# A graph attention layer on one core: an outer loop written out, and four edits of the setup

## Chip, cores and metric

The kernel runs on one core of a Trainium2 chip. The metric is the device time of one execution in microseconds. The engines are TensorE (PE in the profile, its weight loads PEld), VectorE (DVE), ScalarE (ACT), GpSimd (POOL) and SyncE (SP), which issues the DMAs. They run side by side and are ordered by semaphores only.

## What is computed

One graph attention layer over N = 8,192 nodes with 256 features, H = 8 heads of D = 32, and a dense 8,192 x 8,192 adjacency matrix:

```python
h = jnp.maximum(_layernorm(x, axis=-1), 0.0)
# in the layer (its x is the h above):
h = (x @ W.T).reshape(n, H, D)
s_src = jnp.einsum('nhd,hd->nh', h, a_src)
s_dst = jnp.einsum('nhd,hd->nh', h, a_dst)
attn = s_src[:, None, :] + s_dst[None, :, :] + adj[:, :, None] * We[:, 0] + be
attn = jnp.where((adj > 0)[:, :, None], attn, -jnp.inf)
attn = jax.nn.softmax(jax.nn.leaky_relu(attn, 0.2), axis=1)
h_out = jnp.einsum('ijh,jhd->ihd', attn, h).reshape(n, H * D)
return h_out + x @ Wr.T + br        # and x is added to it outside
```

## The kernel before

**Setup.** The 8,192 nodes are 64 tiles of 128. For each tile t, ScalarE normalises (`normal`), TensorE transposes (`flip_x`), ScalarE copies the transposed tile (`flipped`), TensorE projects it (`project`: W, the attention vectors and Wr), ScalarE copies the projection h (`keep_h`, L564) and VectorE copies the 16 attention logits (L766) and adds the residual (`rest`, L770). Four slots hold the results; SyncE stores both to memory (`store_tile`, L307 and L309), and from tile 4 on a slot is written again only when its store has landed (`hp_stored`, `rs_stored`). TensorE's two output banks let it run two tiles ahead of `keep_h` and `rest`. SyncE issues, in this order: the weights, x in eight loads of 1 MB (L283), two adjacency loads of 1 MB (L288), then the stores tile by tile. VectorE computes the variances for eight tiles at a time, after tiles 4, 12, 20 and so on (L748 to L754), and norms after tiles 2, 10, 18. After every 16 tiles (a quarter) `quarter` makes per-node terms; TensorE turns them, and `split` (L799 to L808) writes them as three bfloat16 parts. GpSimd adds x and a bias per tile (L445) and masks the first two adjacency loads (`penalise` L433, `mask` L437) between tiles 24 and 42.

ScalarE fills `sel`, constant rows that TensorE later multiplies with, in one instruction (L571) between `flipped(0)` and `flipped(1)`. After the last tile, VectorE takes the maximum and the minimum of all logits (L826, L827), makes `ends` from them, does the last `split` and loads eight flags from `w_neg` into registers (L868); they choose, head by head, which of two tables a score reads. GpSimd takes the maximum of `ends` over the partitions (L459). ScalarE loads eight scales into registers (L586).

**Main part.** The output rows are worked in 16 blocks (NIB) of 512; in a block, 64 tiles of 128 neighbours are 64 rounds. A round: TensorE transposes the masked adjacency tile into a bank V (`prepare`, L1120), ScalarE makes two tables of it (`keep`, L591 and L592), TensorE adds each head's row term to the bank (`add_row`, L1133), VectorE makes eight scores of 128 x 512 (`score`, L882), ScalarE takes the exponential of two tiles at once with bias `shift` (`exp`, L599), and TensorE sums numerators (L1145) and denominators (L1150). GpSimd adds pairs of exponentials for the denominators (L481) and masks the next adjacency load. The heads of three neighbouring tiles overlap: in round i VectorE scores heads of tiles i, i-1 and i-2, so round 0 of the kernel has 3 scores and round 1 has 6. Scores need no `shift`; exponentials do. `find_shift` (L842 to L863, 16 small steps of VectorE) runs after round 1, and ScalarE waits for it in its first `round_pair`, behind `keep(1)` and before `keep(2)`.

**Order of the code.** In each engine a block is the first octet (8 rounds) written out, with what is left of the block before (its sums are turned, scaled and stored), and then a `Fori` loop over the other seven octets. The blocks come from `over_blocks` (L254): block 0, a `Fori` of seven turns with two blocks in its body (an odd and an even one), and block 15. So each engine's code has bodies for four blocks. In the loop's bodies the block number is a register, and the semaphore waits are against register values. Line 892 takes the denominators of the finished block, once per block from block 1 on; in the last of all it stands behind the rounds.

## Time and profile before

| | |
|---|---|
| median of 3 runs | 5870.17 us (5869.69 to 5870.79) |
| the profiled execution | 5868.21 us |
| its span in the profile | 5866.4 us, mean granted clock 0.993 |
| TensorE busy | 5766.3 us, 98% |
| VectorE busy | 5618.2 us, 96% |
| ScalarE busy | 5427.2 us, 93% |
| GpSimd busy | 5449.3 us, 93% |

The profile is one execution. Its times are in microseconds from the start of the span; an instruction has its line in the kernel, what it writes and reads by name, and its idle time before it with what ended that time. "issue" stands for idle time in which the engine waited for nothing that the profile shows. The granted clock is the share of full speed that TensorE was given; 0.5 is 1.2 GHz and 1.0 is 2.4 GHz.

### The profile page before, as it was taken

The page shows a single profiled execution, that of the slowest core. Times are in us where ns is not written, and L with a number is a line of the kernel's source. Part 1 is how long each engine was busy: PE and PEld are TensorE (multiplying, and loading weights), DVE is VectorE, ACT ScalarE, POOL GpSimd, SP SyncE. Part 2 cuts the span into 40 slices and gives each one's busy share as a digit, 9 for nine tenths or more (in the row PEclk, how much of TensorE's full clock was granted, in tenths as well). Part 3 has the DMA queues.
Part 4 walks back from the last instruction along what each step waited for, and adds up shares of the span by engine and source line. Part 5 has one row for each costly group of instructions (what it writes and reads, how often), then busy time and mean ns, then how long its engine had stood idle before and what let it go on. Part 6 is the DMA issues. An engine that isn't in the chain of part 4 may idle for free. (4 is left out here: it accounts for less than half of the span.)

```text
span 5866.4 us, 183105 instructions
## 1 busy us (share of the span) xinstructions
PE 5766.3 (98%) x66462; PEld 2147.6 (37%) x66463; DVE 5618.2 (96%) x8681; ACT 5427.2 (93%) x6404; POOL 5449.3 (93%) x1183
## 2 busy tenths in 40 slices
PE   7899999999999999999999999999999999999998
PEld 6333333333333333333333333333333333333333
DVE  5799999999999999999999999999999999999998
ACT  5799999999999999999999999999999999999998
POOL 4699999989999999999999999999999999999997
PEclk9899999999999999999999999999999999999999
DMA  5222222222222222222222222222222222222221
GB/s 180 82 71 80 76 79 76 78 76 78 83 70 78 78 76 84 71 83 74 73 86 76 77 77 72 83 78 75 79 83 71 76 77 76 85 73 73 86 76 58
DMA packets 337405, 466.39 MB, mean 80 GB/s; under 512 B 30848, under 2 KB 204032, under 8 KB 337152
## 3 DMA queue, kind: packets, MB, share of 16 engines
q1 hardware_dynamic: 337152, 463.03, 26.9%
q8 instruction: 158, 2.59, 0.2%
q14 instruction: 95, 0.78, 0.0%
HBM read 436.22 MB, written 26.74 MB: 79 GB/s over the span
## 5 line engine op out<-in xcount | busy, mean ns | idle before, releaser
L882 DVE SCALAR_TENSOR_TENSOR ps<-bank,table,work 128x512 f32<-128x512 f32 x8192 | 5494.0, 744 | 143.0 <-PE bank L1133 68.3
L599 ACT ACTIVATE ps<-ps,shift 128x1024 f32<-128x1024 f32 x4096 | 4438.2, 1147 | 298.1 <-DVE ps L882 296.3
L1133 PE MATMUL bank<-drow,sel 128*32 128x512 bf16 x32768 | 2591.0, 381 | 51.1 <-issue 19.9
L481 POOL TENSOR_TENSOR work<-ps 128x2048 f32<-128x2048 f32 (+1 forms) x512 | 2354.1, 4598 | 253.0 <-ACT ps L599 233.0
L1145 PE MATMUL bank<-ps,table 128*32 128x512 f32 x16384 | 2148.8, 593 | 0.0
L433 POOL TENSOR_SCALAR pen<-raw 128x2048 f32<-128x2048 f32 x257 | 1822.0, 7090 | 32.8 <-DMA raw<-in_adj_dram 9.8
L1133 PEld LDWEIGHTS bank<-drow,sel 128*32 128x32 bf16 x32768 | 824.8, 96 | 2388.3 <-DVE ps L882 1381.7
L437 POOL TENSOR_TENSOR raw<-raw,pen 128x2048 f32<-128x2048 f32 x257 | 1184.4, 4609 | 0.0
L1150 PE MATMUL bank<-ps,unit_col 128*8 128x512 f32 x8320 | 1138.4, 593 | 0.2 <-PEq L1283 0.2
L1120 PE MATMUL bank<-eye,raw 128*128 128x128 f32 x4100 | 675.4, 287 | 0.0
L1145 PEld LDWEIGHTS bank<-ps,table 128*32 128x32 f32 x16384 | 501.5, 110 | 367.9 <-issue 21.9
L1120 PEld LDWEIGHTS bank<-eye,raw 128*128 128x128 f32 x4100 | 431.4, 141 | 542.8 <-issue 355.1
L591 ACT ACTIVATE work<-bank 128x512 f32<-128x512 f32 x1025 | 595.4, 581 | 15.6 <-PE bank L1120 12.9
L592 ACT ACTIVATE work<-bank 128x512 f32<-128x512 f32 x1025 | 604.7, 590 | 0.0
L1150 PE MATMUL bank<-work,unit_col 128*8 128x512 f32 x4032 | 527.8, 592 | 0.0
L1150 PEld LDWEIGHTS bank<-ps,unit_col 128*8 128x8 f32 x8320 | 218.7, 90 | 229.3 <-issue 4.3
L1150 PEld LDWEIGHTS bank<-work,unit_col 128*8 128x8 f32 x4032 | 102.0, 90 | 116.1 <-issue 1.2
L445 POOL TENSOR_TENSOR work<-ps,work 128x256 f32<-128x256 f32 x64 | 46.5, 737 | 81.5 <-DVE result L770 81.2
L564 ACT ACTIVATE resid<-bank 128x256 f32<-128x256 f32 x64 | 24.6, 385 | 68.5 <-PE bank L1091 68.5
L1088 PE MATMUL bank<-work 128*128 128x256 f32 x256 | 69.9, 397 | 12.7 <-DVE result L770 7.7
L766 DVE COPY logits<-bank 128x16 f32<-128x16 f32 x64 | 13.4, 244 | 70.8 <-PE bank L1091 70.8
L1091 PE MATMUL bank<-work 128*128 128x272 f32 x256 | 70.8, 400 | 0.0
(115 smaller groups left out, 503.8 us busy)
## 6 DMA issues: line engine op xcount, KB each, us to landing
raw<-in_adj_dram SPq DMA_DIRECT2D x257, 1024.0 KB, 5.3
table<-table_dram SPq DMA_DIRECT2D x512, 272.0 KB
ps<-in_x_dram SPq DMA_DIRECT2D x8, 1024.0 KB, 12.1
table_dram<-resid SPq DMA_DIRECT2D x64, 128.0 KB, 1.8
resid_dram<-result SPq DMA_DIRECT2D x64, 128.0 KB, 1.8
sel<-col_dram SPq DMA_DIRECT2D x512, 12.0 KB
resid<-resid_dram SPq DMA_DIRECT2D x16, 512.0 KB, 4.9
out_dram<-result SPq DMA_DIRECT2D x16, 512.0 KB, 4.0
```

The source lines that it names most:

```text
L433: gp.tensor_scalar(pen[:, :, :], raw[:, s], 0.0, -BIG, ALU.is_le, ALU.mult).then_inc(pen_ready, 4)
L437: gp.tensor_tensor(raw[:, s], raw[:, s], pen[:, :, :], ALU.add).then_inc(masked, 4)
L481: gp.tensor_tensor(dsum[:, s % 2, lo - 4:hi - 4, :], ps[:, lo:hi, 2 * v, :], ps[:, lo:hi, 2 * v + 1, :], ALU.add).then_inc(paired, 2)
L591: nc.scalar.activation(tbl[:, at, 0, :], V[at][:, :], ACT.Copy, scale=-SLOPE / (1.0 - SLOPE))
L592: nc.scalar.activation(tbl[:, at, 1, :], V[at][:, :], ACT.Abs, scale=1.0 / (1.0 - SLOPE))\
L599: nc.scalar.activation(two, two, ACT.Exp, bias=shift[:, h:h + 1], scale=scales[h]).then_inc(p_ready, 1)
L882: v.scalar_tensor_tensor(ps[:, PLACE[h], 2 * v_half + at % 2, :], V[at % 4][:, :], table[:, at // 2, at % 2, C + h:C + h + 1], tbl[:, at % ...
L1091: ins = mm(projB[t % 2][:, 0:C + 2 * H], hnT[:, t % 4, c, :], wall[:, c, C:], start=(c == 0), stop=(c == CK - 1))
L1120: ins = mm(bank[:, c * P:(c + 1) * P], raw[:, at // 4, c, at % 4 * P:(at % 4 + 1) * P], eye[:, :], start=(c == 0), stop=False, is_transpos ...
L1133: ins = mm(V[at % 4][cols, :], sel[:, at // 2, at % 2, h, cols], drow[:, half, :], start=False, stop=False, skip_group_check=True)
L1145: return mm(NUM[m // G][g:g + D, :], table[:, at, j, h * D:(h + 1) * D], ps[:, m, 2 * v + j, :], start=fresh, stop=False, skip_group_check ...
L1150: return mm(DEN[g * D:g * D + H, :], unit_col[:, H - 1 - m:2 * H - 1 - m], what, start=fresh, stop=False, skip_group_check=True)
```

## The change

The loop over pairs of blocks becomes a Python loop, so each engine has 16 block bodies and the block number is a constant in each; the loops over seven octets stay. In the setup: `sel` is filled in four instructions, after `keep_h` of tiles 4, 9, 14 and 19; the maximum and minimum are taken quarter by quarter at the end of `quarter` and joined after the last; the eight flags are loaded after tiles 2, 5, 8, ... 23; an exponential on one column comes after ScalarE's last `keep_h`, ahead of its register loads; `find_shift` runs after round 0; ScalarE's `keep(2)` comes before its wait for the shift.

```diff
         def over_blocks(eng, block):
             block(0, 0, first=True)
-            with eng.Fori(0, (NIB - 2) // 2) as two:
-                block(two * 2 + 1, 1)
-                block(two * 2 + 2, 0)
-            block(NIB - 1, 1)
+            for ib in range(1, NIB):
+                block(ib, ib % 2)
...
-                    sp.wait_ge(sel_ready, 1)
+                    sp.wait_ge(sel_ready, 4)
...
-            act.wait_ge(pick_step, 4)
-            nc.scalar.activation(sel[:, :, :, :, :].rearrange("p s n h j -> p (s n) h j"),
-                                 step_pick[:, :].unsqueeze(1).unsqueeze(3).to_broadcast([P, 8, H, P]),
-                                 ACT.Copy).then_inc(sel_ready, 1)
+            def fill_sel(k):
+                act.wait_ge(pick_step, 4)
+                nc.scalar.activation(sel[:, k], step_pick[:, :].unsqueeze(1).unsqueeze(3).to_broadcast([P, 2, H, P]),
+                                     ACT.Copy).then_inc(sel_ready, 1)
             for t in range(T):
...
                 keep_h(t)
+                if t % 5 == 4 and t // 5 < 4:
+                    fill_sel(t // 5)
+            nc.scalar.activation(warm[:, :], rstd[:, 0:1], ACT.Exp, scale=0.0)
             scales = []
...
                 if first:
+                    keep(r + 2, (2 * s + 2) % 4)
                     act.wait_ge(shift_ready, 1)
...
                     exp(r, 8, 0, v)
-                    keep(r + 2, (2 * s + 2) % 4)
+                    if not first:
+                        keep(r + 2, (2 * s + 2) % 4)
...
                  .then_inc(quarter_ready, 1)
+                by_head = logits[:, :, tiles, :].rearrange("p m t h -> p m h t")
+                v.tensor_reduce(part_high[:, :, g].rearrange("p (m h) -> p m h", m=2), by_head, AX.X, ALU.max)
+                v.tensor_reduce(part_low[:, :, g].rearrange("p (m h) -> p m h", m=2), by_head, AX.X, ALU.min)\
+                 .then_inc(range_part, 1)
...
+                if t % 3 == 2 and len(which) < H:
+                    which.append(v.value_load(w_neg[0:1, len(which):len(which) + 1], min_val=0, max_val=1))
...
-            by_head = logits[:, :, :, :].rearrange("p m t h -> p m h t")
-            v.tensor_reduce(highest[:, :].rearrange("p (m h) -> p m h", m=2), by_head, AX.X, ALU.max)
-            v.tensor_reduce(lowest[:, :].rearrange("p (m h) -> p m h", m=2), by_head, AX.X, ALU.min)\
-             .then_inc(range_ready, 1)
+            dve.wait_ge(range_part, NQ)
+            v.tensor_reduce(highest[:, :], part_high[:, :, :], AX.X, ALU.max)
+            v.tensor_reduce(lowest[:, :], part_low[:, :, :], AX.X, ALU.min).then_inc(range_ready, 1)
...
-            which = [v.value_load(w_neg[0:1, h:h + 1], min_val=0, max_val=1) for h in range(H)]
...
-                    if first and i == 1:
+                    if first and i == 0:
                         find_shift()
```

## Rows read from the trace of the kernel before

**Rows 1.** Windows: stretch and its us; busy PE, PEld, DVE, ACT, POOL; clock, DMA, GB/s.
```profile
959.30:1002.75 43.45, 43.45 (x516) 15.68 (x512) 42.89 (x65) 41.46 (x49) 41.96 (x14) 1.00 0.27 76
1242.50:1248.00 5.50, 5.44 (x36) 1.81 (x40) 2.54 (x4) 2.24 (x3) 5.42 (x3) 0.50 0.03 6
```

**Rows 2.** Timeline (start, us, instruction) of VectorE: line 892 of blocks 1, 2, 3, 14, 15.
```profile
561.99 0.28 DVE L892 TENSOR_REDUCE den<-bank 128x32 f32<-128x128 f32 x1
912.89 0.28 DVE L892 TENSOR_REDUCE den<-bank 128x32 f32<-128x128 f32 x1
1270.36 0.28 DVE L892 TENSOR_REDUCE den<-bank 128x32 f32<-128x128 f32 x1
...
5155.57 0.28 DVE L892 TENSOR_REDUCE den<-bank 128x32 f32<-128x128 f32 x1
5506.55 0.28 DVE L892 TENSOR_REDUCE den<-bank 128x32 f32<-128x128 f32 x1
```

**Rows 3.** TensorE's waits from 215 to 5840 (total, times, longest); timeline at 1242.
```profile
PE bank L1133 <- issue: 19.9, 6, 3.6
...
1242.56 0.62 PE L1133 MATMUL bank<-drow,sel 128*32 128x512 bf16 x4 [3.45 <-issue]
```

**Rows 4.** Page, part 3: a DMA queue, packets, MB, share.
```profile
q8 instruction: 158, 2.59, 0.2%
```

**Rows 5.** Timeline of ScalarE and VectorE in the first projections; in brackets idle before.
```profile
21.20 7.02 ACT L571 ACTIVATE sel<-step_pick 128x8192 bf16<-128x8192 f32 x1
...
32.46 0.17 DVE L766 COPY logits<-bank 128x16 f32<-128x16 f32 x1 [7.57 <-PE bank L1091]
...
39.08 0.39 ACT L564 ACTIVATE resid<-bank 128x256 f32<-128x256 f32 x1 [0.85 <-PE bank L1091]
...
39.09 0.17 DVE L766 COPY logits<-bank 128x16 f32<-128x16 f32 x1 [1.49 <-PE bank L1091]
...
42.78 0.17 DVE L754 TENSOR_SCALAR work<-work 128x8 f32<-128x8 f32 x1
...
45.56 0.17 DVE L766 COPY logits<-bank 128x16 f32<-128x16 f32 x1 [1.79 <-PE bank L1091]
```

**Rows 6.** Line 307 from 28 to 31 us: the first store, issue and landing.
```profile
L307 SPq DMA_DIRECT2D table_dram<-resid x1: 793/793/793, 29.3 to 29.3; - x1
...
DMA to landing us min/median/max: 9.3/9.3/9.3
```

**Rows 7.** Timeline from the last projection to the first score, three engines.
```profile
169.58 0.42 DVE L770 TENSOR_TENSOR result<-bank,work 128x256 f32<-128x256 f32 x1
...
171.56 1.99 DVE L826 TENSOR_REDUCE highest<-logits 128x16 f32<-128x1024 f32 x1
...
177.70 0.29 DVE L808 CAST q_split<-q_mid 128x256 bf16<-128x256 f32 x1
...
183.75 0.75 DVE L882 SCALAR_TENSOR_TENSOR ps<-bank,table,work 128x512 f32<-128x512 f32 x1 [5.75 <-issue]
...
173.78 0.40 PE L1133 MATMUL bank<-drow,sel 128*32 128x512 bf16 x4 [1.64 <-ACT work L592]
```

**Rows 8.** Line 868: ns min/median/max, first and last start.
```profile
L868 DVEq TENSOR_LOAD <-w_neg x8: 298/348/760, 177.7 to 182.9; - x8
```

**Rows 9.** Timeline of the first rounds: VectorE, ScalarE, GpSimd.
```profile
187.93 0.75 DVE L882 SCALAR_TENSOR_TENSOR ps<-bank,table,work 128x512 f32<-128x512 f32 x1 [0.25 <-DVEq L912]
...
195.11 0.16 DVE L863 SCALAR_TENSOR_TENSOR shift<-high_n,high_p 128x8 f32<-128x8 f32 x1
199.79 0.75 DVE L882 SCALAR_TENSOR_TENSOR ps<-bank,table,work 128x512 f32<-128x512 f32 x1 [4.53 <-PE bank L1133]
...
195.38 1.28 ACT L599 ACT_TABLE_LOAD   x1 [19.49 <-DVE shift L863]
...
176.03 0.46 POOL L459 PARTITION_ALL_REDUCE ends_all<-ends  x1 [13.01 <-DVE ends L833]
```

**Rows 10.** Timeline: GpSimd's first mask step, and VectorE beside it.
```profile
74.25 7.14 POOL L433 TENSOR_SCALAR pen<-raw 128x2048 f32<-128x2048 f32 x1
...
76.48 4.94 DVE L754 TENSOR_SCALAR work<-work 128x8 f32<-128x8 f32 x1
```

More of the change, by code:

```diff
@@ L98, in gat_layer @@
         lowest = sb("lowest", [P, 2 * H])
+        part_high = sb("part_high", [P, 2 * H, NQ])
+        part_low = sb("part_low", [P, 2 * H, NQ])
+        warm = sb("warm", [P, 1])
         slope_t = sb("slope_t", [P, H])
@@ L198, in gat_layer @@
         quarter_stored = sem("quarter_stored")
+        range_part = sem("range_part")
         range_ready = sem("range_ready")
@@ L808, in split @@
                 v.tensor_copy(q_split[:, 2, :], q_mid[:, :]).then_inc(quarter_split, 1)
+            which = []
             variance(0)
```

## The prediction

> **What bounds the kernel now.** I read the windows first, then one recurring row of each row block, then the waits of TensorE, then the opening 210 us engine by engine. In an octet (8 of the 1,024 tile rounds) of the steady loop TensorE is busy 43.45 of 43.45 us and VectorE 42.89 [rows 1]. So only stretches in which TensorE stops, runs at its lower clock, or has not begun can give time back. There are two kinds.
>
> The first kind is regular. The reduction of line 892 runs once a block, at the same place in it. From block 1 to 2 it takes 350.90 us and from 14 to 15 350.98, but from 2 to 3 357.47 [rows 2]. Blocks 1 and 2 are the two halves of the body of the loop over pairs; block 3 is its second turn. From block 2 to block 14 lie 12 blocks and six turns: 5155.57 - 912.89 = 4242.68 us, against 12 x 350.90 = 4210.8. The six turns cost 31.9 us, 5.3 each. TensorE shows why: it stands still six times, 19.9 us in all, waiting for nothing that the profile shows (issue), the first time for 3.45 us until 1242.56 [rows 3]. After it TensorE runs at half the granted clock (0.50 from 1242.5 to 1248, 1.2 instead of 2.4 GHz) [rows 1], which is the remaining 12 us. Instruction packets say what is awaited: queue 8 brings 158 in the run [rows 4], about ten to a block, and would need several times that if each of the 128 octets were brought anew. So the inner loop runs from what the engine holds, and the jump back to a body two blocks long goes to code it no longer holds.
>
> The second kind is the start: from the end of the projections (170.0) to the first score of round 2 (199.79) VectorE makes nine scores [rows 7, 9].
>
> **The outer loop written out.** The 14 blocks in it become straight code; nothing is added to a block, and the waits that held a register now hold numbers. In the trace a block entered straight (1 to 2, 14 to 15) costs 350.9 whether its numbers come from a register (2) or are constant (15) [rows 2], so the steady part gains nothing and the six turns go: **-31.9 us**. Bounds: the 19.9 us of standstill alone, if the clock fell for another reason, and 39.4, six of the first turn's 357.47 - 350.90. What is late next at a block's start is what is late in blocks 2, 4, 6 today, and that is in the 350.9.
>
> The Trainium skill, "Runtime: NRT & Kernel Launch", section "Instruction fetch mechanics", says that a taken branch out of a two-page window waits for a fetch, and that a page holds 256 instructions. Taken literally that would also stop TensorE at every turn of the inner loop, over 1,000 instructions long (the octet holds 516 matmuls and 512 weight loads); the trace shows a busy 43.45 us there, so it disagrees for TensorE. The page's other figure, 2,048 instructions for TensorE, agrees. By that figure, too, the sum stays -31.9.
>
> **Constant rows (`sel`) in four pieces.** Today one ScalarE instruction of 7.02 us at 21.20 holds up tile 1, whose logits come at 32.46 after VectorE idles 7.57 us [rows 5]. It looks like 7 us to gain; I book none. Tile 4's copy may not overwrite its slot before the store of tile 0 has landed. That store was issued at 29.3 and took 9.3 us [rows 6], behind the x and adjacency loads: it landed at 38.6, and tile 4 was copied at 39.08 [rows 5]. The loads don't move, so tile 4 can come at most 0.5 us earlier, and behind its residual VectorE has a variance step until 42.9, and tile 7 waits for the residual behind that [rows 5]. Meanwhile there are new costs:
> - After tile 4's copy ScalarE does a piece (7.02/4 = 1.75 us) before it flips tile 6. TensorE, with tiles 0 to 5 done about 34.5, waits from then to about 41.1, and comes back at the lower clock. Tiles 6 and 7 need 2 x 2.0 us at full clock. With 3 to 6.5 us at half speed (5.5 shown after the loop's standstill [rows 1]) tile 7 is done at about 47.5 instead of 45.6: +2.0, bounds 0 and +2.7.
> - The pieces after tiles 9 and 14 exceed ScalarE's idle 0.85 us per tile [rows 5] and the slack of the flip by about 0.4 each: +0.9. The last one, after tile 19, lies before a standstill that is there anyway: GpSimd's mask step of 7.14 us holds VectorE's 8-column instruction for 4.94 [rows 10].
>
> **Ranges by quarters.** Two reductions of 1.99 us (1,024 columns; one is shown) leave the path after the last tile [rows 7]. By columns a quarter costs 0.50 each, 1.0 for both; then two over 64 columns at 0.15 each. Left on the path: the last quarter's 1.0, the joining 0.3 and the semaphore steps, 0.2 (an estimate): 1.5 instead of 3.9 (two such reductions overlap by 0.1), **-2.4**. The first three quarters add 1.0 each to VectorE in tiles where it idles 1.5 of 2.0 us; 0 for each, but the second lies by GpSimd's other mask step, so I take +0.5, bounds 0 and +2. There the Trainium skill, "SBUF — State Buffer", section "Who interferes with whom", speaks for less: on trn2 a reduction never contends with GpSimd for the shared port. By it the +0.5 would be 0.
>
> **Registers.** The eight loads of `w_neg` take 298 to 760 ns each [rows 8]; with their register steps, 0.7 each, they fill the 5.75 us between 178.0 and 183.75 in which VectorE does nothing [rows 7]. Placed one to every third tile they sit in the 1.5 us of idle: **-5.7**, added 0 (if that cover failed, 0.7 at each of eight tiles). What is late next is the first row, which TensorE finished by 174.2 [rows 7], so VectorE starts directly after the split: in the old time frame 177.99 - 2.4 = 175.6, that is 8.15 earlier than 183.75.
>
> **Shift one round earlier, keep ahead of it, table load early.** Today: three scores of round 0, six of round 1 from 187.93, then 16 shift steps of 8 columns (1.9 us), ScalarE's table load (1.28 us from 195.38, after waiting 19.49 for the shift), an exp, and only then the tables of tile 2; round 2 starts at 199.79, 16.0 after the first score [rows 9]. Now: three scores (3.9 us, the start of round 0 to its end at 187.7), shift (1.9), while TensorE prepares tiles and ScalarE makes the tables of tile 2; then round 1's scores with their gaps of today, 0.65 or 1.0 each (4.0 to the last start), and round 2's first 0.7 after: 0.1 + 3.9 + 1.9 + 4.0 + 0.7 = 10.6. **-5.4**, bounds -3 and -8. The maximum over partitions (0.46 from 176.03 [rows 9]) is done long before either way. The early table load stands beside the register loads that ScalarE has before its first table today: 0. TensorE works little through all of this and starts round 2 at its lower clock; I let that stretch move along, 0.
>
> **Sum.** -31.9 + (2.0 + 0.9 + 0.5) - 8.15 - 5.4 = -42.0 us. Against the profiled execution, 5868.21 us with a span of 5866.4: a span of 5824.4 and 5826.2. That execution lies 1.96 below the median of 5870.17; the forecast for the median is 5828.
>
> **Rivals.**
> - The seven microseconds of `sel` are real: the stores are not what tile 4 waits for, or the loads end earlier with them. For it: tile 1 is visibly 6 us late. Against: the landing at 38.6. It would give -31.9 - 6 + 1.5 - 13.5 = -50: 5820.
> - The start gives little: TensorE's low clock stretches rounds 0 and 1, or GpSimd's first pair sums hold round 3, and the pieces cost their upper bound. -31.9 + 5 - 8 = -35: 5835.
> - The change doesn't do what it says for the loop: code that comes straight is also awaited at a block's entry, now that 16 bodies differ, so the 5.3 us stay at six places or move to others. Against: blocks 1 and 2, first entered straight, show none. Only the start's 10 are left: 5860.
> - Slower: the inner loop of a written-out block lies badly in the engine's instruction store, so that its own turns wait. The trace shows four bodies, all good; the new kernel has sixteen, VectorE's and ScalarE's among them. A bad body costs six turns of 5.3 = 32 us. One leaves 5860; it decides from two on (42/32 = 1.3): 5892.
>
> **Chances.** Forecast 0.70 (5822 to 5833), larger start gain 0.10, little from the start 0.12, loop standstill stays 0.03, one bad body 0.02, two or more 0.03. A difference under 0.2% (11.7 us) can't be told from none. The cases at 5860 (10 us faster) count as same: faster 0.92, same 0.05, slower 0.03. The range, 5816 to 5842, takes in the first three cases with the bounds of the start (+4 to -22) and of the loop, and leaves out about one in ten.
>
> **What would show it.** Line 892's row every 350.9 us throughout and no "issue" wait of TensorE over 1 us; if one stays, the loop step is wrong. Tile 4's copy at 38.6 to 39.1 with a wait of ScalarE of several us before it; tile 7 at 46 to 48; the last tile 2 to 4 us later than 169.5. If tile 4 comes at 33, the store step is wrong. VectorE's first score directly behind the split without an issue gap, about 5.6 us after the last residual sum; the first score of round 2 about 10.6 after that. Steady octets of 43.45; any longer ones point to the instruction store.

## The result, and the profile after

The changed kernel took 5826.80 us (median, 5825.30 to 5827.59), the kernel before beside it 5869.93 (5869.07 to 5871.49): a ratio of 0.9925, with a 95% interval of 0.9915 to 0.9936. The forecast was 5828. The profiled execution took 5827.3 us with a span of 5825.5, 40.9 less than the 5866.4 of before; 42.0 had been predicted.

The page after; the first lines are the span and the busy time of each engine, the last a queue that brings instructions (packets, MB, share):

```profile
span 5825.5 us, 179655 instructions
PE 5756.7 (99%) x66463; PEld 2146.2 (37%) x66463; DVE 5614.4 (96%) x8689; ACT 5417.3 (93%) x6408; POOL 5451.5 (94%) x1183
...
q8 instruction: 141, 2.31, 0.2%
```

Queue 8 brings 141 packets instead of 158 [rows 4], though the code is longer.

The loop. The rows that answer to [rows 2], the timeline of VectorE at the denominators of blocks 1, 2, 3, 14 and 15, and to [rows 3], all waits of TensorE from 215 to 5800 us (total, times, longest):

```profile
553.74 0.28 DVE L906 TENSOR_REDUCE den<-bank 128x32 f32<-128x128 f32 x1
904.79 0.28 DVE L906 TENSOR_REDUCE den<-bank 128x32 f32<-128x128 f32 x1
1255.85 0.28 DVE L906 TENSOR_REDUCE den<-bank 128x32 f32<-128x128 f32 x1
...
5117.39 0.28 DVE L906 TENSOR_REDUCE den<-bank 128x32 f32<-128x128 f32 x1
5468.44 0.28 DVE L906 TENSOR_REDUCE den<-bank 128x32 f32<-128x128 f32 x1
```
```profile
PE bank L1147 <- DVE ps L896: 11.6, 31, 0.5
PE bank L1164 <- PEq L1297: 0.2, 1, 0.2
```

From block 2 to 3 it takes 351.06 us instead of 357.47, and the line of 19.9 us against "issue" is gone. But from block 1 to 2, where nothing stood still before, it takes 351.05 instead of 350.90.

The start. Timeline of ScalarE and VectorE in the first projections, the rows that answer to [rows 5], and one window there (stretch, its us, busy PE, PEld, DVE, ACT, POOL, clock, DMA share, GB/s):

```profile
38.23 0.38 ACT L566 ACTIVATE resid<-bank 128x256 f32<-128x256 f32 x1 [8.27 <-DMA table_dram<-resid]
38.51 1.90 ACT L576 ACTIVATE sel<-step_pick 128x2048 bf16<-128x2048 f32 x1
...
42.29 0.17 DVE L776 COPY logits<-bank 128x16 f32<-128x16 f32 x1
...
47.49 0.17 DVE L776 COPY logits<-bank 128x16 f32<-128x16 f32 x1 [2.33 <-PE bank L1105]
```
```profile
36.00:46.00 10.00, 5.27 (x13) 4.16 (x14) 4.67 (x22) 5.23 (x10) 2.18 (x3) 0.50 0.52 176
```

Tile 4's copy comes at 38.23 after 8.27 us of waiting for the store, the piece of `sel` sits behind it, TensorE has the granted clock 0.50, and tile 7's logits come at 47.49 (45.56 before). From the last projection on, the rows that answer to [rows 7, 9]: VectorE, then ScalarE's table load.

```profile
175.19 0.17 DVE L776 COPY logits<-bank 128x16 f32<-128x16 f32 x1 [1.28 <-PE bank L1105]
...
177.27 0.61 DVE L803 TENSOR_REDUCE part_high<-logits 128x16 f32<-128x256 f32 x1
177.80 0.60 DVE L804 TENSOR_REDUCE part_low<-logits 128x16 f32<-128x256 f32 x1
...
181.23 0.75 DVE L896 SCALAR_TENSOR_TENSOR ps<-bank,table,work 128x512 f32<-128x512 f32 x1
...
186.84 0.16 DVE L879 SCALAR_TENSOR_TENSOR shift<-high_n,high_p 128x8 f32<-128x8 f32 x1
190.59 2.07 DVE L896 SCALAR_TENSOR_TENSOR ps<-bank,table,work 128x512 f32<-128x512 f32 x3 [0.25 <-DVEq L926]
...
175.60 1.28 ACT L590 ACT_TABLE_LOAD   x1
```

The first score starts directly behind the last part of the split, with no idle time against its name (5.75 us of "issue" before). The third score of the group at 190.59 is the first of round 2 (it starts at 191.91).

The span as stages, each from timelines of VectorE, in us:

| stage | before | after | difference | predicted |
|---|---|---|---|---|
| span's start to tile 5's logits | 42.86 | 42.29 | -0.6 | -0.5 to 0 |
| tile 5 to tile 7 | 2.70 | 5.20 | +2.5 | +2.0 |
| tile 7 to the last tile, 63 | 123.92 | 127.71 | +3.8 | +1.4 |
| last tile to the first score | 14.26 | 6.03 | -8.2 | -8.15 |
| first score to round 2's first | 16.05 | 10.69 | -5.4 | -5.4 |
| on to score 57 | 34.22 | 33.79 | -0.4 | 0 |
| score 57 to the last score | 5606.79 | 5576.99 | -29.8 | -31.9 |
| last score to the end | 25.61 | 22.76 | -2.9 | 0 |

The first stage hangs on when the store of tile 0 lands: tile 5's logits follow it by 4.1 us in every kernel but the one before, where it is 4.3. With the adjacency loads ahead of it, that landing lay between 38.1 and 41.2 us in executions whose code up to there differs little. So spans of single executions move by up to 3 us without a cause in the edit, and the comparisons below are made by stage.

Two stages among the projections move too. In kernels with the same setup edits (`setup_only`, `fours` and `two_octets` below, and this one) tile 5 to tile 7 takes 4.5 to 5.5 us and tile 7 to the last tile 126.2 to 127.7. A difference below 1.5 us in them shows nothing in a single pair of executions; where it matters, they are taken apart further.

### The profile page after: what moved, and what is told of

It is laid out like the page before. It is cut to its first block and busy times, and to the rows that moved or that the text cites. A ratio compares the mean times of both kernels' runs of the same rounds, so it can differ in the third digit from the quotient of the medians.

```text
span 5825.5 us, 179655 instructions
## 1 busy us (share of the span) xinstructions
PE 5756.7 (99%) x66463; PEld 2146.2 (37%) x66463; DVE 5614.4 (96%) x8689; ACT 5417.3 (93%) x6408; POOL 5451.5 (94%) x1183
## 5 line engine op out<-in xcount | busy, mean ns | idle before, releaser
L1134 PE MATMUL bank<-eye,raw 128*128 128x128 f32 x4100 | 673.2, 287 | 0.0
L1134 PEld LDWEIGHTS bank<-eye,raw 128*128 128x128 f32 x4100 | 430.0, 141 | 544.0 <-issue 345.5
```

Of the source, the lines that this page charges most:

```text
L1134: ins = mm(bank[:, c * P:(c + 1) * P], raw[:, at // 4, c, at % 4 * P:(at % 4 + 1) * P], eye[:, :], start=(c == 0), stop=False, is_transpos ...
```

## Experiments

All kernels compute the whole reference. Where one execution is given, only its stages are compared.

### The loop alone

`loop_only`: the kernel before, with the outer loop written out and nothing else.

```diff
-            with eng.Fori(0, (NIB - 2) // 2) as two:
-                block(two * 2 + 1, 1)
-                block(two * 2 + 2, 0)
-            block(NIB - 1, 1)
+            for ib in range(1, NIB):
+                block(ib, ib % 2)
```

> The kernel before with the loop over row blocks written out and no other edit. If the six turns of the loop are what it costs, line 892 comes every 350.9 to 351.1 us in all blocks, TensorE has no issue wait over 1 us, and the time is 5870 less 30 to 32 (5838 to 5840). The setup stays as it was: first score about 184, first score of round 2 about 200. If code that comes straight is also awaited, standstills of 3 us remain and the gain is under 20. A side question: whether a block whose number is a constant takes 0.14 us more than one whose number is a register, as the trace of the changed kernel suggests (351.05 against 350.91).

Measured: 5839.49 us (5838.74 to 5839.84) against 5870.35, ratio 0.9949 (0.9932 to 0.9966). Its waits of TensorE have one row left, and no "issue":

```profile
PE bank L1131 <- DVE ps L880: 11.3, 30, 0.5
```

Score 57 to the last score is 5577.03 (5606.79 before), and every step of the denominators' row is 351.05 or 351.06. The stages of the start from tile 5 to score 57 are those of before to 0.02 us. So the loop's part is separate from the setup's, and the 0.14 us per block come with the loop's.

### The setup alone

`setup_only`: the changed kernel with the loop over pairs put back (the diff above, reversed).

> The changed kernel with its loop over pairs of row blocks put back. If the two parts add up, it has the changed kernel's start (last tile's residual 175 to 176, first score of round 2 at 191 to 192) and the six turns of 5.3 us: 5870 less 8 to 11 (5859 to 5862). If the loop hid part of the start's gain, it would be within 3 us of 5870.

Measured: 5862.45 us (5859.52 to 5864.03), ratio 0.9986 (0.9977 to 0.9996). The standstill is back:

```profile
PE bank L1149 <- issue: 19.7, 6, 3.4
```

The denominators' steps are 350.92 where a block is entered straight and 355.8 to 356.2 at the six turns. The setup edits alone are thus worth 8 us and the loop alone 31; both together give 43, 4 more than the sum. About 2 of these are the last stage: it is 2.9 us shorter in the changed kernel, but only 0.7 shorter in `loop_only` and 0.4 in `setup_only`. For the other 2 the runs show no cause in the edits.

### Fewer turns: four blocks to a body

`fours`: the changed kernel with three turns over four blocks, then three blocks written out.

```diff
-            for ib in range(1, NIB):
-                block(ib, ib % 2)
+            with eng.Fori(0, 3) as four:
+                block(four * 4 + 1, 1)
+                block(four * 4 + 2, 0)
+                block(four * 4 + 3, 1)
+                block(four * 4 + 4, 0)
+            for ib in range(13, NIB):
+                block(ib, ib % 2)
```

> The changed kernel with row blocks 1 to 12 in a loop of three turns of four blocks and 13 to 15 written out: two jumps back instead of none or six. If the price is that of a jump to code no longer held, two steps of line 906 are longer by 5 to 6.6 us (into blocks 5 and 9), all others are 350.9 to 351.1, and the span is 5825.5 + 11 = 5836 to 5837. If it were the price of a block number in a register, twelve blocks would be longer by 2.6 each.

Measured: 5837.06 us. Waits of TensorE, and VectorE's denominators of blocks 3, 5, 8, 9, 14 and 15:

```profile
PE bank L1152 <- issue: 6.7, 2, 3.5
```
```profile
1257.97 0.28 DVE L911 TENSOR_REDUCE den<-bank 128x32 f32<-128x128 f32 x1
...
1964.90 0.28 DVE L911 TENSOR_REDUCE den<-bank 128x32 f32<-128x128 f32 x1
...
3017.65 0.28 DVE L911 TENSOR_REDUCE den<-bank 128x32 f32<-128x128 f32 x1
3372.25 0.28 DVE L911 TENSOR_REDUCE den<-bank 128x32 f32<-128x128 f32 x1
...
5127.04 0.28 DVE L911 TENSOR_REDUCE den<-bank 128x32 f32<-128x128 f32 x1
5478.09 0.28 DVE L911 TENSOR_REDUCE den<-bank 128x32 f32<-128x128 f32 x1
```

Two jumps back, two standstills, 6.7 us in all. The first costs 706.93 - 2 x 350.92 = 5.1 us (block 3 to 5), the second 354.60 - 350.92 = 3.7 (8 to 9), less than the 5 that were expected. The windows behind the two standstills (stretch, its us, busy PE, PEld, DVE, ACT, POOL, clock, DMA share, GB/s) tell why:

```profile
1938.32:1943.32 5.00, 5.00 (x40) 1.62 (x44) 2.91 (x4) 2.23 (x3) 4.92 (x2) 0.66 0.04 10
3347.37:3352.37 5.00, 5.00 (x60) 1.95 (x64) 4.06 (x6) 2.69 (x4) 4.92 (x2) 1.00 0.05 13
```

Behind the second, TensorE kept the granted clock 1.00, and the jump costs little more than its standstill of 3.5 us. Behind the first the clock fell for 3.4 us and the jump costs 1.9 us more than its standstill of 3.2. So the two parts of the price, standing still and running slowly after it, are seen one by one. The kernel before has the third case: at its first turn the clock was 0.50 for 6.8 us, and the step is 6.6 us longer than 350.91; its other five turns cost 4.7 to 5.2.

Blocks that hold the number in a register step by 350.92, the ones written out with a constant at the end by 351.05. In this one kernel both prices stand side by side: 3.7 and 5.1 us for a jump, 0.14 for a constant. Why a constant costs 0.14 us isn't shown; the runs only tie it to blocks whose number is one.

### Two octets to a turn of TensorE's inner loop

`two_octets`: the changed kernel, with only TensorE's inner loop altered: three turns of two octets and one octet written out, instead of seven turns of one. Other engines keep seven turns.

```diff
-                with pe.Fori(1, OCTS) as o:
-                    for s in range(4):
-                        two_rounds(ib * T + o * 8 + 2 * s, s, half, sums_plain, half, half)
+                with pe.Fori(0, 3) as w:
+                    for s in range(4):
+                        two_rounds(ib * T + w * 16 + 8 + 2 * s, s, half, sums_plain, half, half)
+                    for s in range(4):
+                        two_rounds(ib * T + w * 16 + 16 + 2 * s, s, half, sums_plain, half, half)
+                for s in range(4):
+                    two_rounds(ib * T + 56 + 2 * s, s, half, sums_plain, half, half)
```

> The changed kernel; on TensorE alone the loop over seven octets becomes three turns of two octets and one octet written out, about 2,200 instructions a turn where it was 1,100. If TensorE keeps about 2,000 instructions, its two jumps back per block now go to code that it no longer holds: 32 jumps of 5.1 to 5.3 us, 5825.5 + 165 = 5985 to 5995, and about twice the packets on queue 8. If a jump inside a block is free whatever the body's length, the span stays at 5825 to 5827.

Measured: 5992.14 us, 165 more than the changed kernel, with fewer jumps of TensorE than it. The instruction queue on the page, and TensorE's waits:

```profile
q8 instruction: 613, 10.04, 0.7%
```
```profile
PE bank L1147 <- issue: 103.9, 38, 4.1
```

Two turns in each of 16 blocks jump back to code that was brought before: 32 jumps. The 38 waits are six more than that, and two others, together 4.9 us, stand at L1134: each of these eight is a second stop about 3 us behind a first. From score 57 to the last it takes 5741.1 - 5577.0 = 164 us more, 5.1 for each jump. Packets go from 141 to 613, where twice as many had been expected. The body of one octet (516 matmuls and 512 weight loads, [rows 1]) costs nothing at its turn; at every turn of the body of twice that TensorE stands still and packets come. This is the loop's argument tested where nothing else changes: the standstill depends on how much code lies between the jump and its target.

The Trainium skill, "Runtime: NRT & Kernel Launch", section "Instruction fetch mechanics", gives TensorE room for 2,048 instructions; the two bodies, 1,028 and 2,056 matmuls and weight loads, lie on either side of it, so this agrees. The section's two-page window does not: by it the turn of the smaller body would stall too.

### One fill of `sel`

`sel_whole`: the changed kernel with `sel` filled in one instruction between the first two flips, as before.

```diff
+            act.wait_ge(pick_step, 4)
+            nc.scalar.activation(sel[:, :, :, :, :].rearrange("p s n h j -> p (s n) h j"),
+                                 step_pick[:, :].unsqueeze(1).unsqueeze(3).to_broadcast([P, 8, H, P]),
+                                 ACT.Copy).then_inc(sel_ready, 4)
...
                 keep_h(t)
-                if t % 5 == 4 and t // 5 < 4:
-                    fill_sel(t // 5)
```

> The changed kernel with the constant rows filled again by one instruction before tile 1. If the store of tile 0 is what tile 4 waits for, nothing is lost before tile 5: tile 1 comes 6 us later, tile 5 as before. Then the pieces' cost goes: 2.7 us from tile 5's to tile 7's logits (4.5 to 5.5 with pieces), 125 from tile 7's to the last one's (126.2 to 127.7 with pieces, 123.9 before), so the last tile is 3 to 4 us earlier (171 to 173) and the span 5821 to 5823. If the whole fill really holds the projections by 7 us, the last tile comes at 179 to 182 and the span is 5829 to 5832.

Measured: 5825.13 us. ScalarE's fill and its copy of tile 4:

```profile
19.22 7.02 ACT L573 ACTIVATE sel<-step_pick 128x8192 bf16<-128x8192 f32 x1
...
39.57 0.38 ACT L566 ACTIVATE resid<-bank 128x256 f32<-128x256 f32 x1 [4.20 <-DMA table_dram<-resid]
```

ScalarE waits for the store in both kernels, 4.20 us here and 8.27 in pieces: the 7 us fill is paid mostly out of this wait. Tile 4's logits come 5.4 us later (36.24 and 30.81), tile 5's still 4.1 us behind the store. Tile 5 to 7 takes 2.70 us instead of 5.20 (46.33 - 43.63), tile 7 to 63 126.65 instead of 127.71. By this pair splitting the fill cost 3.6 us; it gained none. Of the 3.6 only 0.6, from tile 9 to 14, repeats in every kernel. In the kernels with a piece behind tile 4's copy, tile 5 to 7 takes 4.1 to 5.5 us, so that part is 1.4 to 2.8.

### All pieces inside the wait

`sel_in_gap`: the four pieces ahead of tile 4's copy, where ScalarE waits.

```diff
+                if t == 4:
+                    for k in range(4):
+                        fill_sel(k)
                 keep_h(t)
-                if t % 5 == 4 and t // 5 < 4:
-                    fill_sel(t // 5)
```

> The changed kernel with all four pieces of the constant rows ahead of tile 4's copy, where ScalarE idles 8.3 us for the store. By the store theory they are hidden there: TensorE resumes 1.8 us earlier, tile 5 to tile 7 takes 3 to 4 us, and the last tile comes 2 to 3.5 us earlier than in the changed kernel (172 to 173.5); span 5822 to 5823.5. If the pieces cost nothing where they are, the span stays at 5825.5.

Measured: 5826.67 us. ScalarE:

```profile
31.62 7.29 ACT L576 ACTIVATE sel<-step_pick 128x2048 bf16<-128x2048 f32 x4
...
40.58 0.38 ACT L566 ACTIVATE resid<-bank 128x256 f32<-128x256 f32 x1 [1.66 <-DMA table_dram<-resid]
```

The pieces fit, and 1.66 us of the wait remain. By stages tile 5 to 7 is 2.83 and tile 7 to 63 127.01, 3.1 us less than after; the time is not shorter because this execution's store landed at 40.5 instead of 38.1. The span of 5822 to 5823.5 us that was expected is missed by that. By stages it confirms `sel_whole`: the fill is nearly free in either place before the landing, whole or cut (tile 5 to 7 is 2.70 and 2.83).

### The adjacency loads behind the stores

`raw_later`: the two 1 MB adjacency loads are issued after the stores of tiles 7 and 11 instead of ahead of all.

```diff
-            for s in range(2):
-                load_raw(0, s, s, s)
             for t in range(T):
                 store_tile(t)
+                if t in (7, 11):
+                    load_raw(0, t // 4 - 1, t // 4 - 1, t // 4 - 1)
```

> The changed kernel with the two adjacency loads of the setup issued after the stores of tiles 7 and 11 instead of ahead of all stores. If tile 0's store waits behind them (and not behind x), it lands at about 33 instead of 38.2, and everything from tile 5 on comes 4 to 6 us earlier: last tile at 169.5 to 171.5, span 5820 to 5822. If x is what it waits for, or the adjacency loads then delay the stores of tiles 8 to 12 by as much, nothing moves: 5825.5.

Measured: 5821.76 us. ScalarE's copy of tile 4:

```profile
34.25 0.38 ACT L566 ACTIVATE resid<-bank 128x256 f32<-128x256 f32 x1 [3.62 <-DMA table_dram<-resid]
```

It comes 4 us earlier, at 34.25; the last x load lands at 33.7 and the store at 34.2, not 5.7 us behind it. Tile 5 follows at 38.29 and the last tile's logits at 169.54 (175.19 after). The store step stands: with the loads between them gone, so is the wait for them; the 3.62 us that ScalarE still waits are behind x.

### The shift after round 1 again

`shift_late`: the shift and ScalarE's order as before; table load and the rest as changed.

```diff
-                if first:
-                    keep(r + 2, (2 * s + 2) % 4)
+                if first:
                     act.wait_ge(shift_ready, 1)
...
-                    if not first:
-                        keep(r + 2, (2 * s + 2) % 4)
+                    keep(r + 2, (2 * s + 2) % 4)
...
-                    if first and i == 0:
+                    if first and i == 1:
```

> The changed kernel with the shift steps again after round 1 and the tables of tile 2 again behind the first exponential, the table load still early. The first score of round 2 then comes 14.5 to 15.0 us after the very first (10.7 with the change, 16.05 before, of which the table load is 1.3): span 5829.5 to 5830. If ordering is worth nothing and the early start already gave it all, 10.7 stays.

Measured: 5832.12 us. The first exponential, and the first score of round 2:

```profile
193.64 1.15 ACT L607 ACTIVATE ps<-ps,shift 128x1024 f32<-128x1024 f32 x1 [11.14 <-DVE shift L877]
...
196.76 0.75 DVE L894 SCALAR_TENSOR_TENSOR ps<-bank,table,work 128x512 f32<-128x512 f32 x1 [3.26 <-PE bank L1145]
```

From the first score (182.12) to round 2's first it takes 14.64 us: 16.05 with neither edit, 10.69 with both. The first difference, 1.4, is put down to the early table load, whose own time is 1.28. The earlier shift and the earlier `keep(2)` are worth 3.9 together; no run has one of them without the other. The prediction's -5.4 was right in sum and had not told the parts apart.

### Ranges whole

`ranges_whole`: maximum and minimum once, after the last tile, as before.

```diff
-                by_head = logits[:, :, tiles, :].rearrange("p m t h -> p m h t")
-                v.tensor_reduce(part_high[:, :, g].rearrange("p (m h) -> p m h", m=2), by_head, AX.X, ALU.max)
-                v.tensor_reduce(part_low[:, :, g].rearrange("p (m h) -> p m h", m=2), by_head, AX.X, ALU.min)\
-                 .then_inc(range_part, 1)
...
-            dve.wait_ge(range_part, NQ)
-            v.tensor_reduce(highest[:, :], part_high[:, :, :], AX.X, ALU.max)
-            v.tensor_reduce(lowest[:, :], part_low[:, :, :], AX.X, ALU.min).then_inc(range_ready, 1)
+            by_head = logits[:, :, :, :].rearrange("p m t h -> p m h t")
+            v.tensor_reduce(highest[:, :].rearrange("p (m h) -> p m h", m=2), by_head, AX.X, ALU.max)
+            v.tensor_reduce(lowest[:, :].rearrange("p (m h) -> p m h", m=2), by_head, AX.X, ALU.min)\
+             .then_inc(range_ready, 1)
```

> The changed kernel with the ranges taken in two reductions after the last tile again. The first score comes 2.2 to 2.4 us later after the last tile's logits (6.04 with the change, so 8.2 to 8.5). If the quarters' reductions are what makes the tiles 7 to 63 slower than before (126.2 to 127.7 us, 126.7 even without pieces of sel, against 123.9), that stretch falls by 1 to 2.5; if it is the flag loads, it stays.

Measured: 5830.22 us. The last tile's logits and the first score:

```profile
173.65 0.17 DVE L776 COPY logits<-bank 128x16 f32<-128x16 f32 x1 [1.27 <-PE bank L1102]
...
182.09 0.75 DVE L893 SCALAR_TENSOR_TENSOR ps<-bank,table,work 128x512 f32<-128x512 f32 x1
```

8.44 us instead of 6.03: the -2.4 of the prediction, to the tenth. But tile 7 to 63 is 125.69 instead of 127.71, 2.0 less. Of these, 1.6 stand in parts of the stage that repeat from kernel to kernel (the table under "The projections" below), so the quarters lose about two thirds of what they win behind the last tile. A quarter's two reductions take 0.61 and 0.60 us (rows above), as long as their share of the columns says and a little more.

### Flags behind the last split

`flags_late`: the eight register loads after the last split, as before.

```diff
-                if t % 3 == 2 and len(which) < H:
-                    which.append(v.value_load(w_neg[0:1, len(which):len(which) + 1], min_val=0, max_val=1))
...
             split(NQ - 1)
+            which += [v.value_load(w_neg[0:1, h:h + 1], min_val=0, max_val=1) for h in range(H)]
```

> The changed kernel with the eight flags loaded after the last split again. First score 11.7 to 11.9 us after the last tile's logits (6.04 with the change). If the loads cost nothing among the projections, tiles 7 to 63 still take 126.2 to 127.7 us; if they are what makes them slower, 124 to 125.5.

Measured: 5834.40 us. The first score:

```profile
187.73 0.75 DVE L895 SCALAR_TENSOR_TENSOR ps<-bank,table,work 128x512 f32<-128x512 f32 x1 [6.07 <-issue]
```

12.18 us from the last tile's logits instead of 6.03, while tile 7 to 63 takes 127.16, within 0.6 of after. The flags are worth 6.1 us. Where they now sit they cost nothing that the runs show: the 0.6 lie between tiles 19 and 24, a part that differs by as much between kernels with the same flags (as tile 5 to 7 does), and all other parts are equal to 0.01.

### GpSimd's mask in slices

`mask_sliced`: the changed kernel, but each of GpSimd's four mask instructions of the setup, 128 x 2048, is cut into four of 128 x 512, one after each of four tiles (22 to 25, 30 to 33, 38 to 41, 46 to 49). GpSimd still adds a tile's x and bias between them.

```diff
-                if t == 24:
-                    penalise(0, 0)
-                elif t == 30:
-                    mask(0, 0)
-                elif t == 36:
-                    penalise(4, 1)
-                elif t == 42:
-                    mask(4, 1)
+                if 22 <= t < 26:
+                    penalise_part(0, 0, t - 22)
+                elif 30 <= t < 34:
+                    mask_part(0, 0, t - 30)
+                elif 38 <= t < 42:
+                    penalise_part(4, 1, t - 38)
+                elif 46 <= t < 50:
+                    mask_part(4, 1, t - 46)
```

> The changed kernel with each of GpSimd's four mask steps of the setup cut in four (7.1 us into 1.8, 4.6 into 1.2), one after each of four tiles. If one long instruction of GpSimd is what stops VectorE's small ones and with them TensorE for 5 us (and then its clock), tiles 7 to 63 take 118 to 122 us instead of 126.2 to 127.7, and the span is 5817 to 5821. If the shared work only moves, it stays at 5825.5.

Measured: 5820.78 us. First the changed kernel at its first mask step (timeline of GpSimd and VectorE, then the window behind it), then the sliced one:

```profile
77.11 7.14 POOL L435 TENSOR_SCALAR pen<-raw 128x2048 f32<-128x2048 f32 x1
...
79.34 4.95 DVE L764 TENSOR_SCALAR work<-work 128x8 f32<-128x8 f32 x1
...
88.36 0.17 DVE L776 COPY logits<-bank 128x16 f32<-128x16 f32 x1 [4.07 <-PE bank L1105]
```
```profile
83.80:90.50 6.70, 6.04 (x15) 4.78 (x16) 0.99 (x7) 1.25 (x3) 2.59 (x4) 0.50 0.63 156
```
```profile
79.47 1.92 POOL L455 TENSOR_SCALAR pen<-raw 128x512 f32<-128x512 f32 x1
...
81.48 0.17 DVE L775 TENSOR_SCALAR work<-work 128x8 f32<-128x8 f32 x1
...
84.85 0.17 DVE L787 COPY logits<-bank 128x16 f32<-128x16 f32 x1 [1.79 <-PE bank L1116]
```

An instruction of 8 columns that starts within GpSimd's 7.14 us one lasts 4.95 us and ends with it (84.29 and 84.25). With slices it starts at 81.48, just behind the end of a slice at 81.39, and lasts 0.17. Behind the long one TensorE has the granted clock 0.50 for 6.7 us, and VectorE waits 4.07 us for it; with slices the clock is 1.00 from 47.2 to 173 us. Tile 7 to 63 takes 119.58 us: 8.1 less than after (6.6 less than `setup_only`, which has the shortest stage with these edits) and 4.3 less than before. GpSimd's own step gets little dearer: 4 x 1.92 is 7.7 against 7.14.

### Together

`best`: the changed kernel with `mask_sliced`, `raw_later`, and two pieces of `sel` ahead of tile 4's copy, one after tile 14 and one after tile 19.

```diff
+                if t == 4:
+                    fill_sel(0)
+                    fill_sel(1)
                 keep_h(t)
-                if t % 5 == 4 and t // 5 < 4:
-                    fill_sel(t // 5)
+                if t in (14, 19):
+                    fill_sel(2 + t // 19)
```

> All that the runs point to, in one: the changed kernel with the adjacency loads behind the stores of tiles 7 and 11, two pieces of sel ahead of tile 4's copy and two after tiles 14 and 19 (where TensorE has just been held up), and GpSimd's mask steps in slices. Against the changed kernel: 7 us from the loads, 6 to 8 from the slices, 1 to 2 from the pieces: 5826.8 - 15 = 5810 to 5814. If the gains overlap (each only uncovers the next limit), 5817 to 5820.

Measured: 5812.46 us (5812.07 to 5812.80) against 5870.54, ratio 0.99 (0.9884 to 0.9917). It beats both kernels, the changed one by 14.3 us. Its profiled span is 5811.0 us. Tile 7 comes at 41.30 instead of 47.49 (store earlier, no piece in the way), tile 7 to 63 takes 118.98 (127.71), and the stages behind add up to within 0.5 us of those of after.

## Why the prediction was right, and where it wasn't

**The loop**, -31.9 predicted. The mechanism holds: `loop_only` has it alone, `fours` scales it with the number of jumps, `two_octets` brings it back in another loop. A jump was put at 5.3 us, with the low clock as the part beyond the standstill. `setup_only` and `fours` show 3.7 to 5.3, and the jump at which the clock stayed high is the 3.7, so the split holds too. What failed is one sentence: "the steady part gains nothing" from numbers that are constants. It loses 0.14 us a block, about 2 us in 14. The prediction took 350.90 and 350.98 [rows 2] as equal; the second is the one step of before that ends in a block with a constant number. Net -29.8.

**`sel`**. The step that it gains nothing, because tile 4 waits for a store behind the loads, holds: `raw_later` and `sel_whole` show it from both sides. So does the cost, +2.0 predicted and +2.5 measured between tiles 5 and 7, with the low clock that was forecast; over all kernels with that piece it is 1.4 to 2.8, so that +2.0 is borne out and the tenths are not. The rival with 7 us from `sel` is refuted: the kernel with the whole fill is no slower. The later pieces were put at +0.9; after tile 9 the stretch is longer by 0.6, after tile 14 by 0.1.

**The projections** are the term that was mis-sized: +1.4 predicted from tile 7 to 63, +3.8 measured. The stage in parts, from VectorE's copies of the logits, in us:

| tiles | before | after | `setup_only` | `sel_whole` | `ranges_whole` | `mask_sliced` |
|---|---|---|---|---|---|---|
| 9 to 14 | 10.20 | 10.78 | 10.79 | 10.20 | 10.79 | 10.79 |
| 14 to 19 | 10.51 | 10.85 | 10.86 | 10.87 | 10.62 | 10.86 |
| 19 to 24 | 16.95 | 18.40 | 16.83 | 17.91 | 18.01 | 12.25 |
| 24 to 40 | 35.78 | 36.82 | 36.83 | 36.82 | 35.78 | 34.82 |
| 40 to 56 | 32.71 | 33.07 | 33.07 | 33.07 | 32.71 | 33.06 |

Tiles 7 to 9 and 56 to 63 take the same in all. Every part but 19 to 24 repeats to 0.02 us where the edits in it are the same.

Of the reductions the prediction said +0.5 with bounds 0 and +2. `ranges_whole` puts them at 0.23, 1.04 and 0.36 in three parts, 1.6 in all (2.0 with the part that doesn't repeat). They don't all sit in VectorE's 1.5 us of idle, since its order is fixed: what stands behind them comes later. The 0.7 by which the second quarter costs more is one instruction of the norm step after tile 34, 8 columns, which starts while GpSimd's third mask step (7.1 us) runs. Before and after:

```profile
108.35 1.85 DVE L761 SCALAR_TENSOR_TENSOR work<-work 128x8 f32<-128x8 f32 x1
```
```profile
113.01 2.56 DVE L771 SCALAR_TENSOR_TENSOR work<-work 128x8 f32<-128x8 f32 x1
```

At the other norm steps, from tile 2 on, it takes 0.7 us; here it takes 1.85 in `ranges_whole` and 0.69 once GpSimd's steps are sliced.

The pieces of `sel` make 0.7 of the +3.8 and the reductions 1.6. The other 1.45 us are in tiles 19 to 24, at the first mask step. The prediction had no term for them, and neither the reductions nor the pieces alone explain them: without the reductions (`ranges_whole`) or without the pieces (`sel_whole`) the part is still 1.0 us longer than before, and with both, in `setup_only`, it is as short as before. What goes with it is how long TensorE runs at the lower clock behind the step: 6.7 us in the window shown with `mask_sliced`, and half of that in the kernel before, at the same place and clock:

```profile
81.60:84.80 3.20, 3.20 (x8) 2.50 (x9) 0.00 (x0) 0.00 (x0) 1.35 (x2) 0.51 0.75 131
```

`loop_only` and `setup_only` have the short stretch too, all other kernels with unsliced steps the long one. Half of the 3.5 us between them, some 1.5 to 1.8, is lost at half speed: an estimate from these two windows, and near the 1.45. Why the low clock lasts longer in one kernel than in another is open. With GpSimd's long instructions cut, in `mask_sliced`, the stage is shorter than in the kernel before in spite of reductions and pieces, so these instructions cost that kernel too; what the reductions still cost beside sliced ones was not run.

The Trainium skill, "SBUF — State Buffer", section "Who interferes with whom", has the port that VectorE and GpSimd share as an exclusive lock, which reductions do not take. The 4.95 us instruction, which ends with GpSimd's, agrees with the lock. That reductions are outside it may hold as well, but it doesn't make their cost 0: the runs have 1.6 us for them, by what they push back.

**Behind the projections.** Ranges -2.4 and flags -5.75, together -8.15; measured -8.2, and one at a time -2.4 and -6.1. Shift and order -5.4; measured -5.4. The stretch behind, up to score 57, was put at 0 and gave -0.4; in `flags_late` and `best` it is as long as before, so this is not the edits' for sure.

**The end**, not in the sum, gave -2.9. The last work of VectorE is a branch over code that runs only in rare cases. The branch and the last instruction behind it, before and after (ns min/median/max, first and last start):

```profile
L265 DVEq COMPARE_BRANCH  x1: 56/56/56, 5862.6 to 5862.6; - x1
...
L48 DVEq DRAIN  x1: 69/69/69, 5866.1 to 5866.1; - x1
```
```profile
L267 DVEq COMPARE_BRANCH  x1: 56/56/56, 5824.5 to 5824.5; - x1
...
L48 DVEq DRAIN  x1: 69/69/69, 5825.1 to 5825.1; - x1
```

From the branch to the drain it is 3.5 us before and 0.6 after. By kernel it is 2.9 to 3.5 in the kernel before, `loop_only`, `setup_only` and `ranges_whole`, and 0.6 in all others. A taken branch whose target is at hand or not, as at the loop's jump, would fit, since the code ahead of it has another length in each; but no kernel changed only this length, so it is argued and not shown.

In sum, the start came out 2.9 worse than forecast among the projections, the loop 2.1 less, and the end gave 2.9 that nobody had counted; the rest, about 1 us in the first stages and up to score 57, makes up the difference to the total: -40.9 instead of -42.0. The forecast is within 1.2 us of the median partly by luck: these errors have both signs, and the 1.45 us of low clock and the 2.9 of the end were in no term. The bad-body rivals, 5860 and 5892, are refuted by the even 351.05.

## What to carry to other kernels

A loop is worth writing out when the step between its turns is longer than the step inside its body and TensorE shows "issue" there; make its body no longer than what turns over free of charge, or leave the loop away. An idle stretch in front of a transfer is cover for work placed before the wait, not behind it, and a step that fits an engine's average idle time can still cost where it stands, 0.3 us here for each quarter, and more (0.7) if a long instruction of another engine holds the stretch behind it: cut that one first. Check small edits by stage, since the landing of one store can shift whole spans by more than the edit is worth.

## What the runs showed of the hardware

- A long jump back of TensorE: 3.1 to 3.6 us of standstill at the outer loop (2.7 to 4.1 for the first stops of `two_octets`). In all it costs 3.7 us where the granted clock stayed 1.00, 4.7 to 5.3 where it fell for 3.4 us, 6.6 where it fell for 6.8, and 5.1 in the mean of the 32 of `two_octets`. Over 1,028 matmuls and weight loads it costs nothing, over 2,056 the full price.
- Straight code with a constant block number is 0.14 us slower in 351 than with one in a register (351.05 and 350.92 in `fours`). The cause is open.
- A store of 128 KB issued behind loads of 1 MB lands with them: 9.3 us [rows 6]. With only x ahead of it, it lands 0.5 us after x's last load, where two adjacency loads in front made it 5.7.
- VectorE's instruction of 8 columns that starts inside GpSimd's 7.14 us one ends with it, 4.95 us later. Cutting 128 x 2048 into four costs GpSimd 0.5 us of its own time for that step, and the cut of all four steps gave the path back 6.6 to 8.1.
- VectorE's branch over skipped code took 0.6 us or 2.9 to 3.5, with the same instructions at that place; the cause is open.
